# A transformer layer with score groups on a bank pair of their own, quadrant masks, a packed last down tile and a new order of work

**Trace summary.** The page is one execution under the profiler, slowest core; times in us unless marked ns, Lnnn a source line. Parts: engine busy times, 40 slices in busy tenths (PEclk is TensorE's granted clock), DMA queues, the critical chain, the costliest instruction groups (busy, mean ns, idle before and its releaser), DMA issues.

```text
span 529.7 us, 12825 instructions
## 1 busy us (share of the span) xinstructions
PE 472.9 (89%) x4353; PEld 381.1 (72%) x4384; DVE 357.2 (67%) x772; ACT 336.3 (63%) x632; POOL 298.8 (56%) x461
## 2 busy tenths in 40 slices
PE   2387869999999999999999999999999999989571
PEld 2265557787878787878788787878787877767461
DVE  3487444959686877868686958596868776754341
ACT  2534545677767777786868686767677776655342
POOL 4541423575656666566758475656566665555344
PEclk9999887999999999999999999999999999997977
DMA  8242332041414142322323141414041322200000
GB/s 261 104 119 69 93 85 81 22 133 51 126 37 125 37 119 63 95 86 71 109 64 116 40 139 40 139 40 126 34 125 33 99 61 78 86 21 21 21 13 28
DMA packets 40880, 42.51 MB, mean 80 GB/s; under 512 B 4240, under 2 KB 38160, under 8 KB 40848
## 3 DMA queue, kind: packets, MB, share of 16 engines
q1 hardware_dynamic: 40848, 42.08, 26.5%
HBM read 12.44 MB, written 4.19 MB: 31 GB/s over the span
## 4 chain that ended last, share of the span: by engine, by line
PE 82%; DVE 5%; ACT 4%; issue 3%; DMA 2%; POOL 1%; SPq 1%; ACTq 0%; POOLq 0%; DVEq 0%
PE g_bank L252 34%; PE f_bank L252 10%; PE pair_bank L474 8%; PE pair_bank L499 7%; PE y_bank L512 6%; PE pair_bank L465 5%; PE g_bank L390 4%; PE y_bank L516 3%; DMA probs<-in_wu 2%; PE g_bank L526 2%; PE g_bank L484 2%; DVE mx L1056 1%; ACT neg_mT L711 1%; ACT probs L793 0%; DVE gu L1097 0%
## 5 line engine op out<-in xcount | busy, mean ns | idle before, releaser
L1056 DVE TENSOR_REDUCE mx<-pair_bank 128x4 f32<-128x1024 f32 (+1 forms) x96 | 117.0, 1221 | 16.3 <-PE pair_bank L474 14.1
L1201 POOL TENSOR_TENSOR h_l<-gu,h_h 128x256 fp32r<-128x256 f32 x96 | 69.5, 731 | 101.7 <-ACT h_h L711 101.7
L793 ACT ACTIVATE probs<-pair_bank 128x1024 f32<-128x1024 f32 x96 | 98.5, 1026 | 21.2 <-PE pair_bank L499 21.1
L1193 POOL TENSOR_SCALAR_AFFINE_SELECT probs<-probs 128x512 f32<-128x512 f32 (+1 forms) x96 | 74.9, 789 | 29.0 <-ACT probs L793 28.7
L820 ACT ACTIVATE th<-g_bank,half_gs 128x256 f32<-128x256 f32 x96 | 45.5, 474 | 48.5 <-PE g_bank L252 48.5
L1093 DVE SCALAR_TENSOR_TENSOR gu<-th,g_bank 128x256 f32<-128x256 f32 x96 | 40.1, 418 | 39.0 <-ACT th L820 36.7
L252 PE MATMUL g_bank<-x1T_h,wg_h 128*128 128x256 f32 x192 | 57.5, 321 | 4.8 <-DVE gu L1097 2.2
L252 PE MATMUL f_bank<-wdn_h,h_h 128*128 128x256 f32 x192 | 57.5, 322 | 0.6 <-POOL h_l L1201 0.6
L474 PEld LDWEIGHTS pair_bank<-k_stack,q_stack 63*128 63x128 f32 x512 | 36.3, 188 | 27.7 <-issue 27.7
L474 PE MATMUL pair_bank<-k_stack,q_stack 63*128 63x256 f32 (+1 forms) x512 | 54.0, 310 | 0.0
L252 PE MATMUL g_bank<-x1T_l,wg_h 128*128 128x256 f32 x192 | 50.6, 285 | 0.0
(11 more groups left out here) (158 smaller groups left out, 1161.5 us busy)
## 6 DMA issues: line engine op xcount, KB each, us to landing
q_stack<-q_h SPq DMA_DIRECT2D x64, 128.0 KB, 2.1
k_stack<-kr_hl SPq DMA_DIRECT2D x48, 128.0 KB, 2.4
xT_raw<-in_xT SPq DMA_DIRECT2D x16, 256.0 KB, 2.6
k_stack<-kn_h SPq DMA_DIRECT2D x32, 128.0 KB, 2.4
q_stack<-q_l SPq DMA_DIRECT2D x32, 128.0 KB, 2.1
xb<-in_x SPq DMA_DIRECT2D x16, 256.0 KB, 2.8
out<-x SPq DMA_DIRECT2D x16, 256.0 KB, 2.2
k_stack<-kn_l SPq DMA_DIRECT2D x16, 128.0 KB, 2.5
```

The costliest lines, as they stand in the source:

```text
L793: nc.scalar.activation(flat(probs_of(i)), flat(pair(f"t{i}", odd)[:, :, :]), ACT.Exp, scale=DH ** -0.5).then_inc(p_exp[i], 1)
L1056: dve.tensor_reduce(row[:, :, j1:j1 + pairs], pair(f"s{i}", odd)[:, :, :].rearrange("p a (j k) -> p a j k", j=pairs), AX.X, ALU.max).then_ ...
L1193: masked = pool.affine_select(out=v, in_=v, compare_op=ALU.is_ge, fill=0.0, base=0, pattern=[[0, v.shape[1]], [1, P]], channel_multiplier=-1)
L1201: pool.tensor_tensor(h_l[0:u, j % 3, :], gu[0:u, j % 3, :], h_h[0:u, j % 3, :], ALU.subtract).then_inc(h_lo[j], 1)
```

**Old kernel.**

| | before |
|---|---|
| time, median of 3 runs | 533.32 us (530.71 to 533.71) |
| time of the profiled execution | 531.85 us |
| its span | 529.7 us |
| TensorE busy | 472.9 us, 89% |
| VectorE busy | 357.2 us, 67% |
| ScalarE busy | 336.3 us, 63% |
| GpSimd busy | 298.8 us, 56% |
| TensorE in the chain that ended last | 82% |

**Computes.**

```python
c_q  = layernorm(x @ W_d_q.T + b_d_q, q_norm_g, q_norm_b)      # 85 wide
c_kv = x @ W_d_kv.T + b_d_kv                                   # 128 + 8 (rotary key)
q = c_q @ W_u_q.T + b_u_q                                      # 16 heads of 8 + 8
k_n, v = layernorm(c_kv[:, :128], ...) @ W_u_kv.T + b_u_kv     # 16 x 8, 16 x 16
k = concat(k_n, rotary(k_r)); q = concat(q_n, rotary(q_r))     # angle by head
probs = softmax(where(causal, q @ k.T / 4, -inf))              # 256 x 256, 16 heads
x = layernorm(x + (probs @ v) @ W_o.T + b_o)
g, u = (x @ gate_w.T) * gate_s, (x @ up_w.T) * up_s            # 704 wide, weights -1, 0, 1
x = layernorm(x + ((silu(g) * u) @ down_w.T) * down_s)
```

**Change tried.**

- Score groups (s) always use one pair of PSUM banks, exp groups (t) the other. Each group thus waits for the reader of the group of its own kind before it.
- The causal mask, added to the scores on TensorE by a product with the identity (128 x 128, bf16), becomes four products of 64 x 64, one for each quadrant of the array. The second half of the heads takes crosswise quadrants, from a copy of the mask with its halves exchanged, which two more DMAs load.
- The last down tile has 64 rows. Its high part stays in partitions 0 to 63, its low part goes to 64 to 127 (written there by VectorE, not by GpSimd), and with the weights loaded twice one product does for two.
- The maxima lie in `mx` as head by half of the tokens, so that one transpose per eight heads gives 16 rows of 128, where there were two of 8 rows.
- The order of calls on all five queues is new, and with it the order of users of the single banks. Among others, t2 and the second maxima transpose go into the next slot, `rotated_keys` goes from the next slot into the one before, and the preparation of the later weights and the bias products go from slots 0 and 1 to the start of slot 0.

The diff, without the orders:

```diff
-SINGLES = [("down", 0), ("kr", 1), ("v", 1), ("x1T", 3), ("gu0", 3), ("gu1", 3), ("gu2", 3), ("gu3", 3), ("gu4", 3),
-           ("ytok0", 2), ("mT0", 1), ("ytok1", 2), ("gu5", 3), ("latT", 0), ("ynT", 2), ("kn", 0), ("wo", 2),
-           ("mT1", 1), ("q", 0)]
-PAIRS = [("t3", 2), ("t4", 2), ("t5", 2), ("s0", 1), ("s1", 1), ("s2", 1), ("s3", 1), ("s4", 1), ("s5", 1),
-         ("t0", 1), ("t1", 1), ("t2", 1)]
+SINGLES = [("down", 0), ("mT1", 2), ("v", 1), ("x1T", 3), ("gu0", 3), ("gu1", 3), ("gu2", 3), ("gu3", 3),
+           ("latT", 0), ("mT0", 1), ("gu4", 3), ("gu5", 3), ("kr", 0), ("ytok0", 2), ("ytok1", 2), ("q", 0),
+           ("ynT", 2), ("kn", 0), ("wo", 2)]
+SCORES = [("s0", 1), ("s1", 1), ("s2", 1), ("s3", 1), ("s4", 1), ("s5", 1)]
+SCORES_T = [("t2", 2), ("t3", 2), ("t4", 2), ("t5", 2), ("t0", 1), ("t1", 1)]
 
...
+        mask_across = sb("mask_across", [P, PER, P], BF16)
...
-        mx = sb("mx", [P, OCTS, TT, HALF])
-        neg_mT = sb("neg_mT", [HALF, OCTS, T], F32R)
+        mx = sb("mx", [P, OCTS, HALF, TT])
+        neg_mT = sb("neg_mT", [TT * HALF, OCTS, P], F32R)
...
         def pair(name, odd):
-            return bank_at(pair_bank, PAIRS, name, odd)
+            return pair_bank[0 if name[0] == "s" else 1]
...
-        def bank_free(pe, t, count, users, name):
-
-            i, back = place(users, name) - 2, 0
+        def bank_free(pe, t, count, users, name, banks=2):
+
+            i, back = place(users, name) - banks, 0
...
-            for dst, src in ((raw_wo, wo), (raw_dn, wdn), (raw_gate, wg), (raw_up, wu)):
+            for dst, src in ((raw_wo, wo), (raw_dn[:, 0:FT - 1, :], wdn[:, 0:FT - 1, :]),
+                             (raw_dn[0:LAST, FT - 1, :], wdn[0:LAST, FT - 1, :]),
+                             (raw_dn[LAST:P, FT - 1, :], wdn[0:LAST, FT - 1, :]),
+                             (raw_gate, wg), (raw_up, wu)):
                 sp.dma_start(dst, src).then_inc(ld_ff, 16)
             sp.dma_start(mask_s[:, :, :], maskb).then_inc(ld_score, 16)
+            for a in range(HALVES):
+                sp.dma_start(mask_across[BASE * a:BASE * (a + 1), :, :],
+                             maskb[BASE * (1 - a):BASE * (2 - a), 1:, :]).then_inc(ld_score, 16)
 
...
                 for a in range(HALVES):
                     view = o[:, a, :].rearrange("p (h k) -> p h k", k=w)[:, :, w - P:w]
-                    pe.matmul(view, identb_s[:, :], maskb_s[:, 0:pairs, :], start=True, stop=False, skip_group_check=True)
+                    for c in range(HALVES):
+                        rows, src = slice(BASE * c, BASE * (c + 1)), slice(BASE * (c ^ a), BASE * (c ^ a) + BASE)
+                        pe.matmul(view[rows], identb_s[src, src], (mask_across[src, 0:pairs, :] if a else maskb_s[src, 0:pairs, :]),
+                                  start=True, stop=False, skip_group_check=True)
...
-                for i in range(TT):
-                    mm = pe.transpose(g[0:HALF, i * P:(i + 1) * P], mx[:, o, i, :], identf_s[:, :])
-                mm.then_inc(mT_pe[o], 1)
+                pe.transpose(g[0:TT * HALF, 0:P], flat(mx[:, o, :, :]), identf_s[:, :]).then_inc(mT_pe[o], 1)
...
-                u = units(j)
                 for i in range(TT):
-                    rows = slice(i * P, (i + 1) * P)
-                    mm = three(pe, f_bank[:, i * D:(i + 1) * D], h_h[0:u, j % 3, rows], h_l[0:u, j % 3, rows],
-                               wdn_h[0:u, j, :], None if exact else wdn_l[0:u, j, :], j == 0 and i == 0, j == FT - 1,
-                               skip_group_check=True)
+                    rows, o = slice(i * P, (i + 1) * P), f_bank[:, i * D:(i + 1) * D]
+                    if j < FT - 1:
+                        mm = three(pe, o, h_h[:, j % 3, rows], h_l[:, j % 3, rows], wdn_h[:, j, :],
+                                   None if exact else wdn_l[:, j, :], j == 0 and i == 0, False, skip_group_check=True)
+                    else:
+                        mm = pe.matmul(o, h_h[:, j % 3, rows], wdn_h[:, j, :], start=False, stop=exact,
+                                       skip_group_check=True)
+                        if not exact:
+                            mm = pe.matmul(o, h_h[0:LAST, j % 3, rows], wdn_l[0:LAST, j, :], start=False, stop=True,
+                                           skip_group_check=True)
                 mm.then_inc(dn_pe[j], 1)
 
...
-                copy(neg_mT[:, o, :], shared(f"mT{o}", odd)[0:HALF, 0:T], scale=-1.0).then_inc(m_neg[o], 1)
+                copy(neg_mT[:, o, :], shared(f"mT{o}", odd)[0:TT * HALF, 0:P], scale=-1.0).then_inc(m_neg[o], 1)
...
-                row = mx[:, i // 3, 0 if small else 1, :].rearrange("p (a j) -> p a j", a=HALVES)
+                row = mx[:, i // 3, :, 0 if small else 1].rearrange("p (a j) -> p a j", a=HALVES)
...
+            def last_hidden_lo(n):
+                j = FT - 1
+                dve.wait_ge(h_hi[j], n)
+                dve.tensor_tensor(h_h[LAST:P, j % 3, :], gu[0:LAST, j % 3, :], h_h[0:LAST, j % 3, :],
+                                  ALU.subtract).then_inc(h_lo[j], 1)
...
-                u = units(j)
-                pool.tensor_tensor(h_l[0:u, j % 3, :], gu[0:u, j % 3, :], h_h[0:u, j % 3, :], ALU.subtract).then_inc(h_lo[j], 1)
+                pool.tensor_tensor(h_l[:, j % 3, :], gu[:, j % 3, :], h_h[:, j % 3, :], ALU.subtract).then_inc(h_lo[j], 1)
```

More of the change, by code:

```diff
@@ L245, in bank_free @@
                     return
-                i -= 2
+                i -= banks
         def three(pe, o, wh, wl, mh, ml, first, last, **kw):
@@ L613, in slot @@
                     down(t, count, count(0), par)
+                if in_slot(t, 0):
+                    bias_products()
+                    v_bias_transpose()
+                    v_bias_product()
                 if live(t, 4):
                     ff_down(count(4), count(5), 4, exact)
[L616 to L619, removed]
+                if live(t, 2):
+                    max_transpose(t, count, count(2), par, 1)
+                    scores_t(t, count, count(2), par, 2)
                 if live(t, 1):
@@ L624, in slot @@
                 if in_slot(t, 1):
[L625 to L629, removed]
+                    inexact_sum()
                 if live(t, 2):
                     pv(count(2), count(3), par, 0)
[L632 to L640, removed]
+                if live(t, 4):
+                    ff_down(count(4), count(5), 5, exact)
                 if live(t, 1):
@@ L648, in slot @@
                 if live(t, 2):
+                    scores_t(t, count, count(2), par, 3)
+                if live(t, 3):
+                    gate_up(t, count, count(3), 1 - par, 2, exact)
+                    gate_up(t, count, count(3), 1 - par, 3, exact)
+                if live(t, 1):
+                    scores(t, count, count(1), 1 - par, 2)
+                if live(t, 2):
+                    scores_t(t, count, count(2), par, 4)
+                    pv(count(2), count(3), par, 1)
+                if live(t, 0):
+                    lat_transpose(t, count, count(0), par)
@@ new lines, in slot @@
+                if live(t, 3):
+                    ff_down(count(3), count(4), 0, exact)
+                if live(t, 1):
+                    max_transpose(t, count, count(1), 1 - par, 0)
+                    scores(t, count, count(1), 1 - par, 3)
+                if live(t, 2):
+                    scores_t(t, count, count(2), par, 5)
+                if live(t, 3):
+                    gate_up(t, count, count(3), 1 - par, 4, exact)
+                    gate_up(t, count, count(3), 1 - par, 5, exact)
@@ L649, in slot @@
+                if live(t, 2):
                     pv(count(2), count(3), par, 2)
                     pv(count(2), count(3), par, 3)
-                if live(t, 1):
-                    scores(t, count, count(1), 1 - par, 2)
+                if live(t, 0):
+                    rotated_keys(t, count, count(0), par)
                 if live(t, 3):
-                    ff_down(count(3), count(4), 0, exact)
+                    ff_down(count(3), count(4), 1, exact)
                 if live(t, 2):
@@ L656, in slot @@
                     to_tokens(t, count, count(2), par, 0)
[L657 to L660, removed]
                     to_tokens(t, count, count(2), par, 1)
                 if live(t, 3):
[L663 to L667, removed]
+                    ff_down(count(3), count(4), 2, exact)
@@ L668, in slot @@
+                if live(t, 0):
+                    queries(t, count, count(0), par)
+                if live(t, 2):
+                    y_transpose(t, count, count(2), par)
                 if live(t, 1):
                     scores(t, count, count(1), 1 - par, 4)
[L670 to L679, removed]
                     scores_t(t, count, count(1), 1 - par, 0)
@@ L685, in slot @@
                 if live(t, 1):
+                    scores(t, count, count(1), 1 - par, 5)
                     scores_t(t, count, count(1), 1 - par, 1)
```

(81 more changed lines are left out.)

132 lines of the change are left out of this document (38 added, 94 removed).

**Forecast.** The prediction took TensorE to bound the repeated part: 0.55 + 0.85 - 0.3 = 1.1 us saved a batch, times 15, about 17 us, with filling and draining unchanged. It forecast 516 us, range 501 to 536.

**Outcome.** New time over old: 1.0122, so slower.

The change made the kernel slower: 536.23 us (median of 13 runs, 535.07 to 538.53) against 531.35 us for the kernel before on the same chips (median of 13, 526.59 to 535.33). The ratio is 1.0122, 95% interval 1.0085 to 1.0159. The profiled execution has a span of 534.0 us, where that of before has 529.7 us.

A forecast was written before the change was run, and what follows sets the result against it.

The forecast's parts named there:

- Filling and draining stay as they are: Start and end of the kernel: predicted unchanged, so the whole gain of about 17 us comes from the repeated part.
- Bound by TensorE in the repeated part: Repeated part: TensorE busy 27.87 of 28.10 us a batch at full granted clock, so TensorE time is what counts.
- 15 batches are worth such a period: Whole kernel: some 15 of the 16 batches each gain the 1.1 us saved per batch, about 17 us.
- The savings: TensorE work per batch: 0.55 us from down tile, maxima transposes and shape changes, 0.85 us from masks if quadrants overlap.
- I add 0.3 us of waits a batch: Score and exp groups, each on one pair of banks: waiting for their own predecessors costs 0.3 us a batch.
- the forecast gain of 1.4: Repeated part, per batch: the 0.55 us and 0.85 us savings, before the 0.3 us of waits is taken off.
- The strongest rival of the prediction: Masks and bank pairs: quadrants overlap only within their diagonal, waits reach 1 us a batch, 540 us; slower given 0.15.

**Why the prediction was wrong.**

**The main cause.** The three savings of TensorE work (quadrant masks, packed last down tile, one transpose of maxima for two) are worth about 10 us, and the new orders, with the bank sharing and the early preparation that come with them, cost 15.7 us. The savings alone, on the old order and banks and with the new VectorE subtraction where VectorE was idle, gave 520.56 us; with the new orders they give 536.23 us. In the profiled spans, 518.7 and 534.0 us, the 15.3 us are 6.9 us of fill, 6.8 us of the repeated part (eleven slots of 27.75 and not 27.13 us) and 1.6 us of drain.

**"Filling and draining stay as they are": this step failed, and with it the sign.** Without the change of the fill the slots and the drain would have left the kernel some 6 us faster than before, where the forecast had 17 us and the run shows 4 us slower. The fifth sequence begins at 119.0 us where it began at 108.9 us, 10.1 us later; the drain became 1.6 us shorter. Three causes in the fill were tested by edits of the kernel after. With the weight preparation back in its old places it took 533.68 us: VectorE had prepared the later weights ahead of the first latent statistics and, from 34.2 to 39.0 us, searched for inexact weights ahead of the second latent sum, for which the first values and scores waited. With unread products in TensorE's early waits it took 532.80 us: the clock, at half from 17 to 64 us, rose for a while at 24 us and again at 51 us. With both pairs of banks for the score groups of slot 1 it took 534.58 us: there nothing stands between the groups, and each had waited for the 1.24 us of maxima before it. Each of these times alone is hardly clear of noise. All three together gave 529.18 us, 7.1 us less than the change, and that is clear. Of the 10.1 us, 5.5 us are then gone in the profiled spans; the savings on the old order also have a fill 3.2 us longer than before, and 1.4 us remain for the order of the calls itself. For the 3.2 us the traces name a likely part, which no run tested: from 40 to 55 us the savings alone had a granted clock of 0.50 and the kernel before 1.00. Executions of one kernel differ too (the 13 runs of before span 8.7 us), so these parts are rough.

**Bound by TensorE in the repeated part: right.** With 27.13 us a slot the savings alone left it busy for 279.89 of 280 us.

**"15 batches are worth such a period": too many.** The savings alone shortened a slot by 1.00 us and the span by 11.0 us: eleven slots' worth, as the 3.2 us that the drain gave went into the fill.

**The savings: right in mechanism and near in size.** The four quadrants of a mask do run at once, four of 512 columns in 0.34 us with one change of shape. Masks and transposes alone cut the slot from 28.13 to 27.54 us, 0.59 us; by the terms of the prediction, on the old order, it would be 0.85 + 0.22 less five added changes of shape of 0.10, 0.57 us. The packed tile gave the rest, from 27.54 to 27.13 us, 0.41 us, where two products and two changes make 0.44 us. One term had the wrong sign: the prediction counted 28 changes of shape before and 27 after, a gain of 0.1 us; the timelines of one slot have 24 and 25. The Trainium skill, "TensorEngine Tiling (Array Packing)", section "Tiling Modes", says that tiles work independently and that a change of tiling mode drains the engine; the masks and the 0.10 us agree with both. Not all tiles gain by it, though. The row halves of the scores start in pairs too, less than 0.01 us apart in the records, but the next pair starts 0.22 us later, so four of 256 columns take 0.43 us, as if one followed the other. The four column strips of the value products, of the same type, start together as well, and the next four 0.22 us later, where one bf16 quadrant of 512 columns takes about as long. Both would fit half the pace for the float32 products in such tiles; no run tests that.

**"I add 0.3 us of waits a batch", for the single pairs of banks: this step failed too.** With score and exp groups side by side the slot should be 28.13 less the forecast gain of 1.4, about 26.7 us; it takes 27.75, so about 1.0 us is lost. From the measured slot of the savings alone, 27.13 us with 27 changes of shape and not 25, it is about 0.8 us. Where the profile shows TensorE waiting, it is not for the pairs: between 120 and 450 us the kernel after has one wait a slot (for whom, us in total, times, longest), ahead of a transpose of the maxima, and a single one of 0.2 us at the same place.

```profile
PE g_bank L493 <- DVE gu L1106: 2.1, 12, 0.2
```

The chain of waits (start, us, what; DVEq is VectorE's queue, issue is time without a wait in the profile) shows how it comes about:

```profile
241.82 0.46 PE pair_bank L484 x4
242.28 0.02 issue
242.30 0.04 DVE mx L1065
242.33 0.08 issue
242.42 0.04 DVEq L1103
242.46 0.98 issue
243.44 0.42 DVE gu L1102
243.86 0.03 issue
243.89 0.49 DVE gu L1106
244.38 0.14 issue
244.52 0.27 PE g_bank L493
```

The transpose of the maxima takes the single bank of the fourth gate tile, and VectorE reads that one only after the maxima of s2, which it takes from 242.30 us on for 1.22 us. Shorter ones, which the profile does not count as idle, show in the starts: some 0.25 us ahead of the transpose of the first normalisation (ScalarE takes the row of maxima first), and less at the tokens, the keys and the output projection. How the loss divides between the order and the bank rotation was not tested.

**The strongest rival of the prediction** was that quadrants do not overlap and that single pairs cost 1 us a slot, 540 us. The time came near it by luck: the quadrants overlap, and no wait for the pairs is seen in the loop; they cost time in slot 1, where the waits for maxima came to 4.9 us.

**What to carry to other kernels.**

A change of work and a new order should be timed apart: here the work alone gives 1.8%, and the order laid out with it takes it all and leaves the kernel 1.2% slower. In a kernel that pipelines 16 sequences through five stages, the fill is a fifth of the time and runs by other waits than the loop, so an order has to be read in its first slots too. A call moved to an engine with time to spare has to stand where that engine is idle and its consumer is far: with the same 0.42 us call at two other places the kernel took 29 and 11 us more than at its best.

**What the runs showed of the hardware.**

**A short wait can cost most of its length again in clock.** With the savings alone and one wait of 1.8 us a slot, the one slot in which the clock stayed full took 29.0 us, 1.9 more than the 27.13 us without the wait. The slots in which it fell took 30.5 or 30.6 us, 1.5 us more. They were ten of eleven in the profiled execution, the slowest of four. In the 4 us behind such a wait the granted clock was 0.63, so TensorE was for most of it at the lower of its two levels, 1.2 and not 2.4 GHz. With the savings undone under the new orders, waits of 2.0 us were followed by a clock of 0.53 over 10 us in five of eleven slots. The waits of the kernel after, 0.2 us by the profile and 0.34 us by the starts, left it at 1.00. The Trainium skill, "TensorE: Matmul & The Clock Gate", section "Part 1: The HAM clock gate", has the half rate as the default state that activity lifts; the unread products agree: the granted clock was full from 24 to 34 us with them and half without.

**The clock column begins late.** In the kernel before it shows 1.00 between 20 and 40 us, yet there products of 256 columns follow each other at 0.21 us, where at full clock they follow at 0.12 us or less:

```profile
25.87 0.41 PE L252 MATMUL g_bank<-latT_l,wkv_h 128*128 128x256 f32 x1
26.08 0.41 PE L252 MATMUL g_bank<-latT_h,wkv_l 128*128 128x256 f32 x1
```

Spacing of equal products tells the clock there, and the column does not. The mean clock of an execution misleads too, it seems for the same reason: the 13 runs of the kernel after have means from 0.92 to 0.97, and those at 0.92 took 535.75 and 536.23 us, one at 0.97 took 538.53 us.

**A VectorE subtraction waits for GpSimd.** The subtraction of 64 x 256 from two SBUF tiles takes 0.42 us, and in 13 slots in a row it took 1.27 us where it began 0.1 us behind a GpSimd mask operation of 1.09 us: it ended 0.3 us after that one. The Trainium skill, "SBUF — State Buffer", section "SBUF: two separate sides", calls the port pair that the two engines share an exclusive lock for VectorE operations with two SBUF inputs against a GpSimd operation that reads SBUF; the trace agrees in the main, though a subtraction that was wholly held up would have ended 0.4 us after the mask operation and not 0.3.
